# Graph attention: two of a step's four row-major masks made on VectorE, 19 instead of 16 score tiles seeded by ScalarE

## The diff under test

In the middle steps VectorE makes the masks of row blocks 1 and 3 with one `tensor_scalar` each, reading and writing a row's two halves in turn; ScalarE keeps blocks 0 and 2. Of a middle step's 32 tiles ScalarE seeds 19 instead of 16 and VectorE 1 instead of 3, so that TensorE's own mask product is left for 12 instead of 13. The order of the pieces in `TABLE` is another one. The first and the last step's sets and tables stay.

```diff
 TABLE = [
...
-    (3, ("max", 1, 1, 2)), (4, ("mask", 1, 2)), (6, ("max", 1, 1, 3)), (7, ("drain",)), (7, ("values", 7)),
...
-    (11, ("max", 1, 2, 2)), (11, ("fill", "q", 2)), (13, ("max", 1, 2, 3)), (13, ("mask", 1, 3)),
...
-    (22, ("add", 3)), (22, ("v",)), (22, ("q",)), (22, ("mask", 2, 0)), (22, ("copy", "q")), (22, ("low", "q")),
...
-    (24, ("divide",)), (24, ("project",)), (25, ("values", 3)), (25, ("mask", 2, 1)), (26, ("add", 5)),
...
+    (7, ("fill", "k", 1)), (7, ("cols", 1, 1)), (8, ("max", 1, 1, 2)), (8, ("fill", "k", 0)), (8, ("mask", 1, 2)),
...
+    (10, ("mask", 1, 3)), (10, ("turn", "denoms")), (10, ("max", 1, 2, 0)), (12, ("max", 1, 2, 1)),
...
+    (21, ("shift",)), (22, ("v",)), (22, ("cols", 1, 2)), (22, ("shift_row",)), (22, ("q",)), (22, ("mask", 2, 0)),
...
+    (24, ("mask", 2, 1)), (24, ("copy", "v")), (24, ("low", "k")), (24, ("values", 3)), (24, ("values", 4)),
...
 BY_VECTOR = ((7, 9, 17, 25, 26, 28, 29),
-             (4, 8, 25),
+             (7,),
              (2, 3, 7, 8, 9, 10, 11, 13))
...
 BY_SCALAR = ((4, 5, 6, 10, 11, 14, 16, 18, 22, 23, 30),
-             (3, 5, 6, 9, 10, 11, 12, 18, 19, 20, 24, 26, 27, 29, 30, 31),
+             (8, 9, 10, 11, 12, 14, 15, 16, 17, 18, 19, 20, 21, 23, 25, 26, 27, 28, 31),
              (12, 14, 15, 16, 19, 27, 30, 31))
...
 EARLY = ((4, 6, 11, 18, 22, 23, 30),
-         (3, 6, 10, 12, 20, 27, 31),
+         (9, 12, 16, 18, 21, 27, 28, 31),
          (12, 14, 15, 16, 27, 30))
+VECTOR_MASKS = (1, 3)
...
+        def by_vector(s, item):
+            return item[2] in VECTOR_MASKS and s >= 1
...
-                if kind == "mask":
+                if kind == "mask" and not by_vector(s, item):
                     to, c = s + item[1], item[2]
                     act.wait_ge(fills, FILLS)
                     mask_free(act, to, c)
...
+                if kind == "mask" and by_vector(s, item):
+                    to, c = s + item[1], item[2]
+                    mask_free(dve, to, c)
+                    nc.vector.tensor_scalar(mask[:, c, :].rearrange("p (a n) -> p n a", a=2),
+                                            adj_in[:, c % 2, :].rearrange("p (a n) -> p n a", a=2), 0, MASKED,
+                                            ALU.is_le, ALU.mult).then_inc(masks_made[c], 1)
```

More of the change, by code:

```diff
@@ L21 @@
 TABLE = [
-    (0, ("cols", 1, 0)), (0, ("fill", "k", 2)), (0, ("fill", "q", 0)), (0, ("cols", 1, 1)), (1, ("fill", "k", 0)),
-    (1, ("max", 1, 1, 0)), (2, ("max", 1, 1, 1)), (3, ("values", 6)), (3, ("fill", "k", 1)), (3, ("fill", "q", 1)),
-    (3, ("max", 1, 1, 2)), (4, ("mask", 1, 2)), (6, ("max", 1, 1, 3)), (7, ("drain",)), (7, ("values", 7)),
-    (7, ("denoms",)), (8, ("turn", "denoms")), (8, ("max", 1, 2, 0)), (10, ("max", 1, 2, 1)), (10, ("values", 0)),
-    (11, ("max", 1, 2, 2)), (11, ("fill", "q", 2)), (13, ("max", 1, 2, 3)), (13, ("mask", 1, 3)),
@@ L27 @@
-    (15, ("cols", 1, 2)), (15, ("max", 1, 3, 0)), (16, ("max", 1, 3, 1)), (17, ("values", 1)), (17, ("fill", "q", 3)),
-    (18, ("recip",)), (18, ("max", 1, 3, 2)), (18, ("fill", "k", 3)), (19, ("max", 1, 3, 3)), (20, ("shift",)),
-    (20, ("cols", 1, 3)), (20, ("shift_row",)), (21, ("norm", 2)), (21, ("add", 1)), (21, ("add", 2)),
-    (22, ("add", 3)), (22, ("v",)), (22, ("q",)), (22, ("mask", 2, 0)), (22, ("copy", "q")), (22, ("low", "q")),
-    (23, ("k",)), (23, ("values", 2)), (23, ("copy", "v")), (23, ("copy", "k")), (24, ("low", "k")),
@@ L32 @@
-    (24, ("divide",)), (24, ("project",)), (25, ("values", 3)), (25, ("mask", 2, 1)), (26, ("add", 5)),
-    (26, ("stats",)), (26, ("add", 6)), (26, ("max", 2, 0, 0)), (28, ("max", 2, 0, 1)), (28, ("values", 4)),
-    (28, ("values", 5)), (29, ("max", 2, 0, 2)), (31, ("add", 7)), (31, ("pow",)), (31, ("max", 2, 0, 3)),
+    (0, ("cols", 1, 0)), (2, ("fill", "q", 3)), (2, ("max", 1, 1, 0)), (6, ("max", 1, 1, 1)), (6, ("values", 6)),
+    (7, ("fill", "k", 1)), (7, ("cols", 1, 1)), (8, ("max", 1, 1, 2)), (8, ("fill", "k", 0)), (8, ("mask", 1, 2)),
@@ new lines @@
+    (8, ("add", 1)), (9, ("max", 1, 1, 3)), (9, ("values", 7)), (9, ("denoms",)), (9, ("drain",)),
+    (10, ("mask", 1, 3)), (10, ("turn", "denoms")), (10, ("max", 1, 2, 0)), (12, ("max", 1, 2, 1)),
+    (12, ("fill", "q", 1)), (13, ("values", 0)), (13, ("recip",)), (13, ("cols", 1, 3)), (14, ("divide",)),
+    (14, ("max", 1, 2, 2)), (15, ("max", 1, 2, 3)), (16, ("values", 1)), (16, ("max", 1, 3, 0)),
+    (16, ("fill", "k", 2)), (18, ("fill", "q", 2)), (18, ("max", 1, 3, 1)), (18, ("values", 2)),
@@ new lines @@
+    (18, ("max", 1, 3, 2)), (18, ("fill", "q", 0)), (19, ("add", 2)), (19, ("fill", "k", 3)), (20, ("max", 1, 3, 3)),
+    (21, ("shift",)), (22, ("v",)), (22, ("cols", 1, 2)), (22, ("shift_row",)), (22, ("q",)), (22, ("mask", 2, 0)),
+    (22, ("copy", "q")), (23, ("k",)), (23, ("add", 3)), (23, ("copy", "k")), (23, ("low", "q")),
+    (24, ("mask", 2, 1)), (24, ("copy", "v")), (24, ("low", "k")), (24, ("values", 3)), (24, ("values", 4)),
+    (24, ("project",)), (26, ("norm", 2)), (27, ("max", 2, 0, 0)), (27, ("add", 5)), (27, ("values", 5)),
@@ L35 @@
+    (28, ("max", 2, 0, 1)), (30, ("max", 2, 0, 2)), (31, ("add", 6)), (31, ("stats",)), (31, ("add", 7)),
+    (31, ("pow",)), (31, ("max", 2, 0, 3)),
 ]
```

## What the kernel has to compute

```python
Q, K, V = (jnp.einsum('bnd,hde->bhne', x, W) for W in (Wq, Wk, Wv))   # x: 8 graphs x 1024 nodes x 128; 4 heads of 32
scores = jnp.einsum('bhne,bhme->bhnm', Q, K) * scale
scores = jnp.where(adj[:, None] > 0, scores, -jnp.inf)                 # adj: 8 x 1024 x 1024 int32
attn = jax.nn.softmax(scores, axis=-1)
heads = jnp.einsum('bhnm,bhme->bhne', attn, V)
y = x + concat(heads) @ Wo.T + bo
out = (y - mean(y)) / sqrt(var(y) + 1e-5)
```

## Where the time went without the edit

| | before |
|---|---|
| median of 3 runs | 579.7 us (577.78 to 579.77) |
| the profiled execution's own time | 576.85 us |
| its span from the first to the last instruction | 574.9 us |
| PE, DVE, ACT, POOL busy | 94%, 82%, 86%, 78% of the span |
| TensorE clock granted, mean | 0.966 |
| idle of PE put down to waits for VectorE's row maxima | 3.2 us in all |

### One profiled run, no edit

The page is one execution under the profiler, slowest core; times in us unless marked ns, Lnnn a source line. Parts: engine busy times, 40 slices in busy tenths (PEclk is TensorE's granted clock), DMA queues, the critical chain, the costliest instruction groups (busy, mean ns, idle before and its releaser), DMA issues.

```text
span 574.9 us, 9504 instructions
## 1 busy us (share of the span) xinstructions
PE 540.6 (94%) x2798; PEld 266.1 (46%) x2844; DVE 473.9 (82%) x841; ACT 492.7 (86%) x860; POOL 449.9 (78%) x203
## 2 busy tenths in 40 slices
PE   5397999999999999999999999999999999999993
PEld 2233444445454454445454454445454454444331
DVE  1396988988899888988899888988899888989594
ACT  3034889999998999999999999999999999998890
POOL 5400668698988979798988979798988989899935
PEclk9557999999999999999999999999999999999998
DMA  3997792488826893579826995589926993622011
GB/s 139 216 252 192 173 216 78 132 176 215 221 61 177 216 242 86 141 185 217 224 58 175 227 231 88 135 194 218 216 66 170 213 226 72 185 57 56 2 36 38
DMA packets 111490, 89.44 MB, mean 156 GB/s; under 512 B 75984, under 2 KB 93008, under 8 KB 111440
## 3 DMA queue, kind: packets, MB, share of 16 engines
q1 hardware_dynamic: 110576, 87.13, 62.1%
q0 software_dynamic: 576, 1.57, 1.2%
q10 hardware_dynamic: 288, 0.13, 0.1%
HBM read 42.40 MB, written 4.46 MB: 82 GB/s over the span
## 4 chain that ended last, share of the span: by engine, by line
PE 82%; issue 6%; POOL 4%; DMA 2%; ACT 2%; DVE 1%; SPq 1%; POOLq 0%; DVEq 0%; ACTq 0%
PE scores L477 23%; PE job L502 21%; PE heads_acc L487 19%; PE scores L476 6%; PE job L508 5%; PE job L531 4%; PE job L515 2%; PE job L543 2%; POOL prob_sums L345 2%; DMA q_stack<-q_hi 1%; POOL y_norm L429 1%; SPq L331 1%; ACT probs L566 1%; DMA wk_sb<-wk 1%; POOL concat L434 1%
## 5 line engine op out<-in xcount | busy, mean ns | idle before, releaser
L631 DVE CUSTOM_DVE_ANT_0 masked_scores<-job,mask 128x1024 bf16<-128x1024 f32 x256 | 303.8, 1221 | 35.8 <-PE job L502 35.2
L566 ACT ACTIVATE probs<-scores 128x512 f32<-128x512 f32 x512 | 284.0, 600 | 32.7 <-PE scores L477 24.6
L477 PE MATMUL scores<-q_stack,k_stack 97*128 97x512 f32 x512 | 233.3, 501 | 6.0 <-DVE scores L622 3.2
L345 POOL TENSOR_TENSOR prob_sums<-prob_sums,probs 128x2048 f32<-128x2048 f32 x45 | 206.8, 4596 | 16.2 <-ACT probs L566 11.4
L345 POOL TENSOR_TENSOR prob_sums<-probs 128x2048 f32<-128x2048 f32 x30 | 139.1, 4635 | 82.3 <-ACT probs L566 79.6
L502 PE MATMUL job<-k_stack,q_stack 96*128 96x512 f32 x512 | 172.9, 423 | 11.4 <-DMA k_stack<-k_lo 5.9
L477 PEld LDWEIGHTS scores<-q_stack,k_stack 97*128 97x128 f32 x512 | 99.1, 194 | 97.9 <-issue 48.1
L575 ACT ACTIVATE scores<-mask_cols 128x512 f32<-128x512 bf16 x243 | 141.0, 614 | 2.1
L487 PE MATMUL heads_acc<-probs,values 128*32 128x512 f32 x1024 | 133.4, 603 | 0.0
L502 PEld LDWEIGHTS job<-k_stack,q_stack 96*128 96x128 f32 x512 | 98.7, 200 | 50.4 <-DVE row_max L631 26.6
L601 ACT ACTIVATE mask<-adj_in,masked 128x1024 bf16<-128x1024 int32 x64 | 73.3, 1148 | 22.4 <-DMA adj_in<-adj 16.1
(11 more groups left out here) (45 smaller groups left out, 261.8 us busy)
## 6 DMA issues: line engine op xcount, KB each, us to landing
adj_in<-adj SPq DMA_DIRECT2D x64, 512.0 KB, 3.9
q_stack<-q_hi SPq DMA_DIRECT2D x64, 128.0 KB, 3.4
k_stack<-k_hi SPq DMA_DIRECT2D x56, 128.0 KB, 2.5
x_t<-x_cols SPq DMA_DIRECT2D x8, 512.0 KB, 4.8
q_stack<-q_lo SPq DMA_DIRECT2D x32, 128.0 KB, 3.4
x_res<-x SPq DMA_DIRECT2D x16, 256.0 KB, 4.1
out<-y_norm SPq DMA_DIRECT2D x16, 256.0 KB, 2.6
k_stack<-k_lo SPq DMA_DIRECT2D x28, 128.0 KB, 2.5
```

The costliest lines, as they stand in the source:

```text
L345: ops.tensor_tensor(prob_sums[:, i].rearrange("p h n -> p (h n)"), before.rearrange("p h n -> p (h n)"), probs[:, g % RING].rearrange("p h ...
L477: nc.tensor.matmul(bank[:], k_stack[par][:, h, mt * P:mt * P + P], q_stack[par][:, half, h, :], start=False, stop=True, skip_group_check=t ...
L566: nc.scalar.activation(probs[:, (t // H) % RING, t % H, :], scores[(s * TILES + t) % 3][:], ACT.Exp, scale=SCALE).then_inc(probs_ready, 1)
L631: nc.vector.tensor_tensor_reduce(out=masked_scores[:, slot, :], in0=job[slot][:], in1=mask[:, c, :], scale=1.0, scalar=LOWEST, op0=ALU.sub ...
```

## Timing with the edit

Slower: a run takes 9.8% more time than it did.

The change makes the kernel slower: 635.22 us, median of 4 runs, against 579.37 us, median of 4 runs, before; the ratio is 1.0982, with a 95% interval from 1.0955 to 1.1009. The profiled execution took 633.79 us, with a span of 631.9 us. All ratios here compare executions at an undisturbed clock; in a second, slower state TensorE is granted a lower clock, and those executions are left out of the ratios.

The account below looks back on a forecast made before the run. ScalarE and TensorE together were taken as the limit; their parallel relief gave about 6 us off 579.7, near 574 us, with VectorE's added masks and dropped seeds and idle time nearly cancelling. Range 565 to 581 us.

Parts of the forecast that it names:

- VectorE takes on 27 masks, 33 us: Middle steps: VectorE's 27 new masks, priced by the nearest row of the same 1024 columns, 1.225 us, add 33 us.
- VectorE's seeds go, with their idle time, 19.3 + 13.7 us: Middle steps: VectorE gives up 28 seeds, 19.3 us, and the idle time ahead of them, 13.7 us, nearly cancelling its masks.
- ScalarE is relieved of 6.6 us, TensorE of up to 5.5: Middle steps: ScalarE loses 31.0 us of masks, gains 24.4 of seeds; TensorE loses 14 mask products, 5.5 us at most.
- The rival: VectorE's 27 masks ahead of row maxima hold up job buffers: 13.5 us on, 6 off, about 587 us; slower by over 0.5%: 0.13.

## Afterwards

### Why the prediction was wrong

The prediction said 574 us; the measured time is 635.22 us.

**The main cause.** VectorE's new mask instruction and GpSimd's instructions do not run at the same time (called the hold below), and written with the halves in turn one mask lasts 2.9 us. With these masks made in plain order, in a form that lasts 1.215 us and leaves GpSimd alone, and all else as changed, the kernel took 583.43 us: 51.8 of the 56 us are gone. The hold costs time by itself: masks in plain order that have it took 0.687 us in the median, less than the 1.215, and yet the kernel took 621.64 us. Length costs time by itself too: masks that leave GpSimd alone but keep VectorE for 2.4 us each gave 598.93 us, and for 4.8 us each 702.80. So of the 51.8 us, 15.5 come with VectorE's stay up to 2.4 us a mask, and some 36 with the hold and the last 0.5 us of each mask together. How these 36 divide is not isolated: by the slopes between the three runs without a hold, about 13 and 44 us of the kernel's time for each us by which every mask is longer, the last 0.5 us is worth 6 to 21 us, which leaves 15 to 30 for the hold; this is an estimate.

GpSimd's busy time rose from 449.9 to 526.1 us; with all masks back on ScalarE and the rest as changed it was 471.8, so that some 54 us are the masks'. In five of the seven middle stretches it was busy for 59.3 of 60 us or more, with next to no slack left. TensorE waited 30.8 us for job buffers that VectorE gave back late, and 7.2 us for GpSimd's sums, against 0.6 us and none before, and ran for some 64 us at its lower clock, against 39 (from the mean clocks, 0.949 and 0.966).

The Trainium skill, in "SBUF — State Buffer", section "Who interferes with whom", says that VectorE's second pair of SBUF ports is GpSimd's only one, that it is locked for a whole instruction, and that `tensor_scalar` can take it except in the form that also writes out its accumulator. The traces agree as to who stops whom: 2.83 us beside the mask for var_eps, an instruction of GpSimd that had taken 0.24, 7.17 us for a mask that started with an addition of 4.54 us, and rstd, another small instruction of GpSimd, at its usual 1.037 us beside masks with an accumulator, where the 2.9-us masks had stretched it to 1.778 on average.

**VectorE takes on 27 masks, 33 us: failed, the term and its kind.** The 1.225 us came from a subtraction of the same 1,024 columns, but one that reads PSUM and reads and writes in order. The masks took 86.3 us: 27 of the median 2.907 us are 78.5, and nearly all of the rest is two masks that waited behind an addition of GpSimd. The order of writing is the reason for the 2.907: with one side of the instruction in turn only, the written side gave 2.884 us in the median and the read side 0.694 where the mask had not to wait; in plain order on both it took 0.687. A row with the same count of columns is no price for another pattern of access.

**GpSimd had no term at all: failed, the step that mattered.** The prediction itself quoted a window with GpSimd at 53.47 of 60 us, more loaded than VectorE, and then summed over three engines. It took a mask on VectorE for a matter of VectorE. Plain order does not mend it: a mask of 0.687 us that still needs GpSimd to stand aside gave 621.64 us, as six of the 27 masks had to wait behind one of GpSimd's additions of 4.6 us, and TensorE's granted clock fell to its lower level, 1.2 GHz, behind each of them.

**VectorE's seeds go, with their idle time, 19.3 + 13.7 us: right.** Busy time fell by 19.3 us and the idle time ahead of the seeds by 17.3.

**ScalarE is relieved of 6.6 us, TensorE of up to 5.5: right as counts, wrong as a gain.** ScalarE's masks fell by 30.7 us and its seeds rose by 25.2, a relief of 5.5; TensorE's mask products fell by 3.8. But with the short masks that leave GpSimd alone, at the very price that the sum had used, the time was 583.43 us, 1.009 of before, and not 574. The relief did not reach the end. What took it up there is not isolated; what is seen is that GpSimd's normalisation of the output (y_norm) went from 0.828 to 1.235 us a piece, 24 us in all, because the new order sets VectorE's own addition of two SBUF tiles beside it, and that GpSimd was busy for about 56 of 60 us.

**The rival, each mask may hold up the two job buffers, and so TensorE, by 0.5 us, 587 us: the right side, far too small.** Job buffers are where TensorE waited, but in the changed kernel hardly for the row maxima that the rival named: 3.8 us, as good as the 3.2 before. The 30.8 us were for buffers behind other work of VectorE. Only with VectorE's masks put into the order of before was it the row maxima, 93.7 us, and that kernel took 722.22 us with masks of 5.1 us. The 0.5 us came from no row; the whole loss is 2.1 us for each of the 27 masks.

### What to carry to other kernels

Before moving work to VectorE, list what GpSimd does in the same stretch: an elementwise instruction from SBUF to SBUF may stop it, or be stopped by it for the whole of a long GpSimd instruction, and short does not mean harmless. Price an instruction by a row with the same pattern of access, on the written side above all. Where a busy GpSimd must not be stopped, a form that leaves it alone can be worth more than a form that is faster: here masks of 1.2 us without the hold gave 583.43 us, and of 0.69 us with it 621.64 us.

### What the runs showed of the hardware that was not expected

- Writing bf16 entries with a row's halves in turn made one 128 x 1024 instruction take 2.907 us instead of 0.687, and with an accumulator 4.774 instead of 1.215; reading int32 in that order took 0.694 us where the mask had not to wait for GpSimd. The Trainium skill, in "SBUF — State Buffer", section "Door 1: The DMA port swizzle", notes 16-byte lines in SBUF and a penalty for each access that goes to a new one. The slow writing agrees with that, though no run here shows that lines are its reason; the read side, which changes lines as often, cost next to nothing, and for it the measurement decides.
- The hold goes both ways: a GpSimd instruction of 0.24 us took 2.83 beside a mask, and a mask that starts 0.03 us ahead of an addition in the trace could still lose, 5.13 us instead of 0.69.
- VectorE's addition of two SBUF tiles stretched GpSimd's y_norm as well, from 3.13 to 5.1 or 5.2 us for four pieces.
- Behind waits of some 3 us on TensorE its granted clock was 0.50 to 0.58 for some 6 us, so such a wait is paid more than once.
